# Latent kept in natural order with a reordered copy for the values, reciprocals in PSUM, later fills, another order of work

### What does this kernel compute?

```python
def _L0_ffn_ref(x, ...):                    # D=256, H=16, HD=16, L=64, E=8
    h = _rmsnorm(x, gamma1)
    q = (h @ Wq + bq).reshape(b, t, H, HD)
    kv = ((h @ Wdown + bdown) @ Wup + bup).reshape(b, t, H, 2 * HD)
    k, v = jnp.split(kv, 2, axis=-1)
    att = softmax(einsum('bthd,btgd->bthg', q, k) / sqrt(HD))
    out = einsum('bthg,btgd->bthd', att, v).reshape(b, t, D)
    x = x + (out @ Wo + bo)
    h2 = _rmsnorm(x, gamma2)
    gate = softmax(h2 @ Wg + bg)
    combined = einsum('btd,edf,bte->btf', h2, We, gate)
    return x + combined

x = x + 0.5 * _L0_ffn_ref(_layernorm(x), ...)
x = x + _L0_attn_ref(_layernorm(x), ...)    # 8 heads of 32, 512 tokens, biases
x = x + 0.5 * _L0_ffn_ref(_layernorm(x), ...)
```

### Which lines change?

The latent is stored in natural token order; ScalarE makes one copy of it per job in the values' order (`la_v`), and GpSimd a copy of that copy's high part beside rows of ones (`one_v`). The key product reads `la` and `la_one`, the value product `la_v` and `one_v`. The reciprocals of the attended sums go to a free end of PSUM bank 4, and the `attend` banks are held until `mult`. `at` shares its memory with a buffer that the attention's exponentials use, and is zeroed anew before the second feed-forward part (`at_zero`). Four fills by GpSimd are made at `norm_outer`, and that step comes after the first two `xs`. The written durations of some steps and the whole table of priorities are replaced.

```diff
-WIDE = {"val": ("val_turn",), "attend": ("out_turn",)}
+WIDE = {"val": ("val_turn",), "attend": ("mult",)}
...
-            put("POOL", 1520, ("norm_outer", 0), norm)
+            put("POOL", 4500, ("norm_outer", 0), norm, ("xs", 0, 1))
...
+                put("ACT", 1100, ("la_v", s), ("la_lo", s, part(1)), ("val", s - 1))
+                put("POOL", 620, ("one_v", s), ("la_v", s))
-                put("PE", 940, ("val", s), ("la_lo", s, part(1)), ("la_one", s, part(1)), ...
+                put("PE", 940, ("val", s), ("one_v", s), ...
...
-            put("PE", 1085, ("attend", c), ("at", c), *((f"val_{w}", c) for w in "PA"), ("out_turn", c - 1))
+            put("PE", 1085, ("attend", c), ("at", c), *((f"val_{w}", c) for w in "PA"), ("mult", c - 1))
...
-SOONER = {"at": 48700, "oT_hi": 39700, "gate_sub": 29200, ... "stats": -36800, "part": -40100, ...}
+SOONER = {"oT": 41800, "norm_outer": 39900, "h2_hi": 33300, ... "stats": -61900}
-FIRST = {1: -800, 2: 100}
+FIRST = {0: 300, 1: -3300, 2: 200, 7: 6500}
...
+        at = kvcs_more[:, 0:NR * 2 * H].rearrange("p (r z h) -> p r z h", z=2, h=H)
-        rc = sb("rc", [P, NR])
-        at = sb("at", [P, NR, 2, H])
...
 elif name == "key":
-    terms = [(by_tile(la)[:, i], wu[:, 0, 0:D]), (by_tile(la_one)[:, i], wu[0:HALF + 2, 1, 0:D])]
+    cols = slice(i * P, (i + 1) * P)
+    terms = [(la[:, cols], wu[:, 0, 0:D]), (la_one[:, cols], wu[0:HALF + 2, 1, 0:D])]
 elif name == "val":
-    terms = [(la[:, cols], wu[:, 0, D:]), (la_one[:, cols], wu[0:HALF + 2, 1, D:])]
+    terms = [(la_v[:, cols], wu[:, 0, D:]), (one_v[:, cols], wu[0:HALF + 2, 1, D:])]
...
 elif name == "la_lo":
-    own.step(e.tensor_tensor(kept[up], made[low], kept[low].bitcast(F32), ALU.subtract))
-    e.tensor_tensor(kept[up], made[up], kept[up].bitcast(F32), ALU.add)
+    own.step(e.tensor_tensor(la[up, cols], psum[low, b, cols], la[low, cols].bitcast(F32), ALU.subtract))
+    e.tensor_tensor(la[up, cols], psum[up, b, cols], la[up, cols].bitcast(F32), ALU.add)
...
 elif name == "mult":
-    r_ = rc[:, :].rearrange("p (z h) -> p z h", z=2)
+    r_ = psum[:, 4, BANK - NR:].rearrange("p (z h) -> p z h", z=2)
...
 elif name == "la_hi":
-    e.activation(by_tile(la)[0:L, span(tiles)], psum[0:L, b, :].rearrange("p (i n) -> p i n", i=NT)[:, span(tiles)], ACT.Copy)
+    e.activation(la[0:L, cols], psum[0:L, b, cols], ACT.Copy)
+elif name == "la_v":
+    e.activation(la_v.rearrange("p (n i) -> p n i", i=NT), la[:, :].bitcast(F32).rearrange("p (i n) -> p n i", i=NT), ACT.Copy)
+elif name == "at_zero":
+    e.wait_ge(a_norm, units - 1)
+    e.memset(at[:, :, :, :], 0.0)
+elif name == "one_v":
+    e.tensor_scalar(one_v[0:HALF, :], la_v[0:HALF, :].bitcast(F32), 1.0, 1.0, ALU.mult, ALU.mult)
```

More of the change, by code:

```diff
@@ L26 @@
         "a_hT": ("a_hT_hi", "a_hT_lo"), "qk": ("part",), "v": ("v_out",), "scores": ("top",)}
-WIDE = {"val": ("val_turn",), "attend": ("out_turn",)}
+WIDE = {"val": ("val_turn",), "attend": ("mult",)}
 TAKEN = RING | WIDE
 BY_JOB = {"stats", "norm", "xs", "hT", "hT_hi", "hT_lo", "down", "la_hi", "la_one", "la_lo", "q", "q_turn", "q_up", "q_zero",
-          "key", "key_turn", "val", "val_turn", "oT", "oT_hi", "oT_lo", "x1_norm", "x1_base", "wo", "x1", "square", "rms2", "half", "xs2", "h2T", "h2_hi", "h2_lo",
+          "key", "key_turn", "la_v", "one_v", "val", "val_turn", "oT", "oT_hi", "oT_lo", "x1_norm", "x1_base", "wo", "x1", "square", "rms2", "half", "xs2", "h2T", "h2_hi", "h2_lo",
           "gate", "gate_copy", "gateT", "gate_sub", "gate_exp", "gate_soft"}
@@ L118, in all_steps @@
         for k in range(KC):
-            put("POOL", 1100, ("we_lo", k, n), ("split_hi", 6 + k))
+            put("POOL", 1250, ("we_lo", k, n), ("split_hi", 6 + k))
     for s in range(2 * B):
@@ L137, in all_steps @@
             own = (w,) if split == 2 else (0, 1)
-            put("PE", size(940, 490), ("down", s, w), *(("hT_lo", s, p) for p in own), ("key", s - 1, own[-1]), ("val", s - 1), ("split_lo", 0))
+            put("PE", size(940, 490), ("down", s, w), *(("hT_lo", s, p) for p in own), ("key", s - 1, own[-1]), ("la_v", s - 1), ("split_lo", 0))
             put("ACT", size(580, 370), ("la_hi", s, w), ("down", s, w))
-            put("POOL", size(570, 360), ("la_one", s, w), ("la_hi", s, w), ("key", s - 1, own[-1]), ("val", s - 1))
-            put("DVE", size(1330, 800), ("la_lo", s, w), ("la_hi", s, w))
+            put("POOL", size(570, 360), ("la_one", s, w), ("la_hi", s, w), ("key", s - 1, own[-1]))
+            put("DVE", size(1450, 900), ("la_lo", s, w), ("la_hi", s, w))
         for p in range(NT // 2):
@@ L144, in all_steps @@
             put("PE", 1405, ("q", s, p), ("hT_lo", s, p), ("scores", c - 2), ("split_lo", 1))
-            put("DVE", 1030, ("q_turn", s, p), ("q", s, p))
+            put("DVE", 990, ("q_turn", s, p), ("q", s, p))
             put("ACT", 510, ("q_up", s, p), ("q_turn", s, p))
@@ L149, in all_steps @@
                 *((f"key_{w}", c - 2) for w in "PA"), ("split_lo", 3))
-            put("DVE", 1030, ("key_turn", s, p), ("key", s, p))
+            put("DVE", 990, ("key_turn", s, p), ("key", s, p))
             for w, engine, ns in (("P", "POOL", 1405), ("A", "ACT", 2850 if c == 2 * B else 1270)):
@@ L158, in all_steps @@
             put("ACT", 520, ("exp", c), ("top", c))
-            put("DVE", 1450, ("at", c), ("exp", c), ("attend", c - 1))
+            if c == 2 * B:
+                put("POOL", 950, ("at_zero", B), ("normalise", units - 2))
+            put("DVE", 1400, ("at", c), ("exp", c), ("attend", c - 1), ("at_zero", B) if c == 2 * B else None)
             if not p:
-                put("PE", 940, ("val", s), ("la_lo", s, part(1)), ("la_one", s, part(1)), ("values", units - 2 * NT - 1) if s >= B else None,
+                put("ACT", 1100, ("la_v", s), ("la_lo", s, part(1)), ("val", s - 1))
+                put("POOL", 620, ("one_v", s), ("la_v", s))
+                put("PE", 940, ("val", s), ("one_v", s), ("values", units - 2 * NT - 1) if s >= B else None,
                     *((f"val_{w}", c - 3) for w in "PA"), ("split_lo", 3))
-                put("DVE", 2005, ("val_turn", s), ("val", s), ("normalise", units - 2) if s == B + 1 else None)
+                put("DVE", 1920, ("val_turn", s), ("val", s), ("normalise", units - 2) if s == B + 1 else None)
             for w, engine, ns in (("P", "POOL", 1405), ("A", "ACT", 2850 if c == 2 * B else 1270)):
@@ L168, in all_steps @@
                         ("values", units - 1) if c == 2 * B + 1 else None)
-            put("PE", 1085, ("attend", c), ("at", c), *((f"val_{w}", c) for w in "PA"), ("out_turn", c - 1))
-            put("DVE", 750, ("out_turn", c), ("attend", c))
-            put("DVE", 900, ("mult", c), ("out_turn", c), ("oT", s - 1, p))
+            put("PE", 1085, ("attend", c), ("at", c), *((f"val_{w}", c) for w in "PA"), ("mult", c - 1))
+            put("DVE", 850, ("out_turn", c), ("attend", c), ("normalise", units - 1) if c == 2 * B else None)
+            put("DVE", 1040, ("mult", c), ("out_turn", c), ("oT", s - 1, p))
         for p in range(NT // 2):
@@ L179, in all_steps @@
             if s % B < 2:
-                put("ACT", 820, ("x1_norm", s, p), *base)
+                put("ACT", 985, ("x1_norm", s, p), *base)
                 put("POOL", 1220, ("x1_base", s, p), ("x1_norm", s, p))
@@ L203, in all_steps @@
             put("DVE", size(340, 320), ("gate_sub", s, w), ("gateT", s, w))
-            put("ACT", size(480, 240), ("gate_exp", s, w), ("gate_sub", s, w))
-            put("DVE", size(540, 520), ("gate_soft", s, w), ("gate_exp", s, w))
+            put("ACT", size(760, 380), ("gate_exp", s, w), ("gate_sub", s, w))
+            put("DVE", size(650, 620), ("gate_soft", s, w), ("gate_exp", s, w))
         for i in range(NT):
@@ L287 @@
 NARROW = ("scores", "attend")
[L289 to L297, removed]
-FIRST = {1: -800, 2: 100}
+SOONER = {"oT": 41800, "norm_outer": 39900, "h2_hi": 33300, "exp": 29900, "one_v": 25200, "rms2": 24100, "h2_lo": 23200,
+          "q_turn": 22700, "gate_copy": 22000, "finish": 21100, "oT_hi": 20900, "normalise": 18800, "part": 17400,
+          "la_v": 16300, "wo": 14200, "attend": 13300, "gateT": 12600, "we_lo": 11200, "h2T": 11000, "fold": 10800,
+          "ct": 9800, "gate": 9100, "columns": 8600, "max": 7500, "la_one": 6500, "y": 6500, "key_P": 5900, "v_bias": 5700,
+          "gate_exp": 4100, "hT": 3600, "oT_lo": 3400, "out_turn": 2400, "q_up": 2200, "x1": 1700, "x1_norm": 1000,
+          "add": 800, "val_P": 600, "shift": 200, "hT_hi": -400, "val_A": -700, "x1_base": -1000, "v_out": -1000,
+          "key": -1100, "key_A": -1100, "top": -1700, "v": -2400, "q_zero": -2500, "rest_lo": -2900, "norm": -3000,
+          "down": -3100, "split_lo": -3500, "qk": -4000, "inverse": -4200, "at_zero": -4700, "values": -4700,
+          "spread": -9600, "xs2": -11700, "norm_first": -12400, "last": -12900, "hT_lo": -14200, "square": -20000,
```

(58 more changed lines are left out.)

### What did one profiled run look like?

One profiled execution on the slowest core, in us unless ns is written; L12 is line 12 of the kernel. 1 busy time (PEld: TensorE's weight loads), 2 busy tenths in 40 slices (PEclk: granted clock), 3 DMA queues, 4 the chain that ended last, 5 costly groups with the idle time before them and its releaser, 6 DMA issues.

```text
span 1044.1 us, 28145 instructions
## 1 busy us (share of the span) xinstructions
PE 994.7 (95%) x11187; PEld 781.9 (75%) x11187; DVE 876.1 (84%) x1303; ACT 642.4 (62%) x1283; POOL 772.8 (74%) x789
## 2 busy tenths in 40 slices
PE   8799999999999989999999999887999999999998
PEld 7678888888888766666666667566888787888886
DVE  7888888888877469999999999997988888888764
ACT  5566555565665357777778777674665565655642
POOL 7878596686865549899899899995776775956734
PEclk8899999999999999999999999998999999999999
DMA  6020000000000000000000000000000000000001
GB/s 205 19 96 2 2 3 1 3 1 3 2 2 2 1 1 2 1 2 2 2 2 2 1 2 2 1 2 2 2 22 1 23 1 23 22 2 22 22 2 41
DMA packets 7856, 14.21 MB, mean 14 GB/s; under 512 B 1834, under 2 KB 5549, under 8 KB 7727
## 3 DMA queue, kind: packets, MB, share of 16 engines
q1 hardware_dynamic: 7726, 12.41, 3.5%
HBM read 8.21 MB, written 4.19 MB: 12 GB/s over the span
## 4 chain that ended last, share of the span: by engine, by line
PE 71%; DVE 17%; issue 6%; POOL 3%; ACT 2%; DVEq 0%; ACTq 0%; POOLq 0%
PE psum L505 49%; PE psum L907 5%; PE psum L917 4%; PE psum L933 4%; DVE oT L1236 3%; DVE late L1242 3%; PE psum L687 2%; PE psum L677 2%; DVE at L1126 2%; DVE X L1210 2%; PE psum L818 1%; PE psum L833 1%; POOL late L1624 1%; DVE kvcs L1100 1%; DVE late L1135 1%
## 5 line engine op out<-in xcount | busy, mean ns | idle before, releaser
L505 PE MATMUL psum<-we,h 128*128 128x512 f32 x1536 | 390.7, 401 | 0.3 <-DVE X L1210 0.2
L505 PEld LDWEIGHTS psum<-we,h 128*128 128x128 f32 x1536 | 279.4, 189 | 61.9 <-issue 1.1
L1236 DVE TENSOR_REDUCE oT<-psum 128x128 fp32r<-128x1024 f32 x128 | 154.5, 1218 | 15.5 <-PE psum L907 14.9
L1436 ACT ACTIVATE kvx<-psum 128x1024 f32<-128x1024 f32 x126 | 129.1, 1025 | 62.2 <-PE psum L917 60.6
L1373 ACT ACTIVATE late<-psum,gate 128x256 f32<-128x256 f32 x252 | 104.9, 467 | 95.5 <-PE psum L505 59.4
L1210 DVE SCALAR_TENSOR_TENSOR X<-psum,gate,X 128x256 f32<-128x256 f32 x260 | 124.3, 480 | 44.0 <-PE psum L505 35.9
L1578 POOL TENSOR_TENSOR late<-late 128x512 f32<-128x512 f32 x63 | 81.4, 1292 | 98.1 <-ACT late L1373 98.0
L1242 DVE TENSOR_REDUCE late<-kvx 128x256 f32<-128x2048 f32 x63 | 143.4, 2276 | 0.2 <-POOL late L1624 0.2
L1624 POOL TENSOR_TENSOR kvx<-kvx,late 128x2048 f32<-128x2048 f32 x32 | 125.5, 3923 | 16.5 <-ACT late L1443 16.4
L1624 POOL TENSOR_TENSOR late<-kvx,late 128x2048 f32<-128x2048 f32 x31 | 121.9, 3933 | 20.3 <-ACT late L1443 20.3
L917 PE MATMUL psum<-oT,neg_id 128*128 128x512 f32 x256 | 89.0, 428 | 13.9 <-DVE oT L1236 13.7
(11 more groups left out here) (167 smaller groups left out, 2011.4 us busy)
## 6 DMA issues: line engine op xcount, KB each, us to landing
X<-in_L_attn_hidden_states SPq DMA_DIRECT2D x8, 512.0 KB, 5.6
out<-X SPq DMA_DIRECT2D x7, 512.0 KB, 2.6
X<-in_L_ffn_We SPq DMA_DIRECT2D x2, 1024.0 KB, 10.9
out<-X SPq DMA_DIRECT2D x1, 384.0 KB, 2.3
kvx<-in_L_ffn_Wq SPq DMA_DIRECT2D x1, 256.0 KB, 3.4
kvx<-in_L_ffn_Wup SPq DMA_DIRECT2D x2, 128.0 KB, 3.0
kvx<-in_L_ffn_Wo SPq DMA_DIRECT2D x1, 256.0 KB, 5.2
X<-in_L_attn_Wk SPq DMA_DIRECT2D x1, 256.0 KB, 2.8
```

Source lines behind the costliest of these rows:

```text
L505: ins = e.matmul(out_ap, l, r, start=(n == 0), stop=(n == len(terms) - 1))
L1236: e.tensor_reduce(mr[g // 2 % 2][:, queries(g)], heads(g), AX.X, ALU.max).then_inc(a_max, 1)
L1436: e.activation(exponentials(u)[:, queries(g), :], heads(g), ACT.Exp, scale=float(D) ** -0.5).then_inc(a_exp, 1)
```

### How fast was the old version?

| | |
|---|---|
| time, median of 3 (lowest to highest) | 1046.87 us (1045.01 to 1047.17) |
| profiled execution: time, span | 1045.93 us, 1044.1 us |
| busy: TensorE matmul / weight load | 994.7 us (95%) / 781.9 us (75%) |
| busy: VectorE / ScalarE / GpSimd | 876.1 (84%) / 642.4 (62%) / 772.8 us (74%) |
| chain that ended last, by engine | TensorE 71%, VectorE 17%, issue 6%, GpSimd 3%, ScalarE 2% |
| mean granted TensorE clock | 0.985 of full speed |

### What happened to the run time?

Faster: a run takes 2.2% less time than it did.

The changed kernel takes 1023.46 us (median of 4 runs, 1021.58 to 1024.36) against 1046.42 us before: a ratio of 0.978, with a 95% interval of 0.9762 to 0.9798. The profiled execution has a span of 1021.0 us.

What follows compares the result with a forecast made beforehand. The prediction took TensorE to bound the kernel where the change acts. From 1046.9 us it took 14 for key matmuls and 1 more, giving about 1032 us, range 1024 to 1040.

Steps and rivals of the forecast that it cites:

- what bounds: From 130 to 180 us, among plain feed-forward jobs, TensorE was said to set the pace, busy 49.66 of 50 us.
- the key term: Key matmuls on TensorE: contiguous weight loads were to save 0.12 us each, counted as 14 us outside jobs 0 and 8.
- reciprocals in PSUM hold the attended banks: At the multiply: the banks are held through it, also under expert matmuls; no size was given.
- the latent writes as a partial return: Before the values: shorter latent writes were to return partly the about 1.7 us added there; no size of their own.
- the longer way to the values: Before the value product: about 1.7 us longer, covered by expert matmuls except in jobs 0 and 8.
- a few microseconds either way: Order of work in the whole kernel: new priorities may shift the time by a few microseconds, faster or slower.
- a loss of up to 1 us at the turn: Zeroing the weights' tile at the turn to the second feed-forward may cost up to 1 us.
- a further 1 us off: In the sum for the whole kernel: 1 us subtracted beside the 14 us, with no gain named for it.
- what was added: A permuting copy on ScalarE, about 1.1 us, and 0.62 us more on GpSimd, 16 times each.
- The way in which the kernel could have ended slower: Longer value path and later bank release: TensorE waits about 1 us more in 16 jobs; about 1052 us; slower 0.05.
- The later fills: Fills made later than before were to cost about nothing.

### Why was the prediction right in its direction and too small?

**Main cause of the measured outcome.** The changed kernel took 23 us less (1023.46 against 1046.42). It is bound by TensorE, and three things that held TensorE up got shorter, in an order of work laid out for them. Strided weight loads of the key product account for 10 of the 23 us: put back alone in the changed kernel they cost 10.1 us, and taken alone out of the kernel before they saved 10.0. The other 13 us are what is left, and they hang on VectorE's and ScalarE's steps ahead of TensorE together with the new order. With the strided latent writes put back alone the kernel took 1037.72 us, 14.3 more; with the reciprocals put back in SBUF alone it took 1034.0 us, 10.5 more. Neither the order nor the prices (what each step costs its engine) give these 13 us by themselves: the new order with all old prices (strided keys, strided latent writes, reciprocals in SBUF) took 1061.41 us, and the new steps under the old priorities 1052.18 us, both slower than before. The sizes are therefore not shares that add up to 23; in the new order the three add up to 35, and all old prices together cost 38.

**Right: what bounds.** The step that took a stretch of feed-forward jobs, away from the start and the turn, as TensorE's (49.66 of 50 us busy) held. It is 50.00 of 50 us after.

**Right in mechanism, too large in size: the key term.** 128 key matmuls at 0.12 us each, counted as 14 us outside the first and the ninth job, which are done in two halves (112 x 0.12 is 13.4), measured 10. With strided keys put back alone, 12 first loads of a block are hidden behind 512-column matmuls ahead of them, and the 8 matmuls of the second job, at a lower granted clock (0.63), lose next to nothing; the other 92 pay 0.115 us each, 10.6 us in all. The distance of two starts in the middle of a block was taken for every matmul.

**Wrong: "reciprocals in PSUM hold the attended banks" and no more.** This is the step that failed most plainly. The prediction saw only a cost in them and had no term for a gain. The mean of the multiply before, 972 ns, beside others of the same shape at some 690 ns, held the sign that was not read: not a slow multiply, but 14 of 32 held up behind GpSimd, one of them for 5.42 us. With reciprocals in PSUM the longest is 0.69 us, TensorE's waits for the multiply fell from 7.6 to 1.4 us, and the run with SBUF reciprocals lost 10.5 us.

**Wrong: the latent writes as a partial return.** The prediction set the shorter writes only against the longer way to the values, let expert matmuls cover both, and put no term for them in the sum; VectorE had 8 of 50 us free. Idle time on average is not slack in the chain: with the writes put back at a stride, each 0.4 us longer on VectorE and 0.5 on ScalarE, TensorE waited 10.6 us for the latent and for the experts' input, against 3.7, and the kernel lost 14.3 us.

**Wrong in size: new priorities as "a few microseconds either way".** With the old priorities put back alone the kernel took 1052.18 us, 28.7 more than with the new ones. With all old prices the new ones gave 1061.41, 15.5 more than the kernel before. The prediction counted the order as a small term of its own; these runs show a large one that depends on the steps.

**Wrong in size: the start and the turn.** The text had a loss of up to 1 us at the turn, by the zeroing; the sum (1046.9 - 14 - 1) took a further 1 us off and named no gain for it. With the loss counted as one it would have come to about 1034, still further from what was measured. The profile has a gain of 5.3 us at the turn and 3.3 in the start. That the zeroing lies at the turn was right (0.95 us on GpSimd at 693.06), but it held nothing up that was seen.

**Right: what was added costs little.** The two copies took 1.17 and 0.62 us, against 1.1 and 0.62 forecast, and the values did not wait for them. The way in which the kernel could have ended slower, a longer path to the values in each job, did not happen in the new order. Under the old priorities the gain was lost, but by waits for the widened keys (12.5 us), the adding-up of the experts' products (6.5) and the attention weights (6.4).

**Open.** The change also lets the next job's latent be written once the keys and the copy are done, where before it had to wait for the value product; no run took that back alone. The later fills were not tried alone, nor the old priorities with entries for the new steps, so how much of the 13 us another order could have had without the shorter steps is not known. Between the new order's 15.5 us loss at old prices and its 23 us gain at new ones, no split into "order" and "steps" is meaningful without that. Nor do the traces say how the gain divides beyond the key and value matmuls: TensorE's busy time fell by 21.7 us and its idle time by 1.4, and the key and value matmuls make up 11.5 of these 23.

### What carries over to other kernels?

Read the stride of a matmul's weights as a price on TensorE, but only for those loads that no long matmul ahead of them hides. Look at the longest of a group of instructions and not only at the mean: one multiply of 5 us in a chain that TensorE waits for costs more than its share of busy time says. A fixed order of work fits the durations that it was made for; try a new step and its new order together, since each alone may be slower than what was there.

### What did the runs show that was not expected?

A multiply of 512 columns a partition with both inputs in SBUF took up to 5.98 us with plain keys alone in the kernel before, and 5.42 in the kernel before itself, while GpSimd had instructions in an unbroken row, against 0.69 us with one input in PSUM; beside one and the same row, at the turn, it was 4.93 us with both in SBUF and 0.69 with one in PSUM. Such a multiply ended about 0.55 us after the end of a GpSimd instruction. Which one differs: with the reciprocals put back in SBUF, the longest outlasted four groups of GpSimd instructions, from 707.02 to 711.15 us; another, begun at 74.21, ended at 75.98, in the midst of a GpSimd instruction that had begun at 75.39 and took 1.72 us. What decides whether the multiply gets in between two of them is not shown.
